# Three sets of logits made at earlier slots of TensorE's round

### What does this kernel compute?

```python
def _top_p_attention(X, W1, W2, W3):
    q = X @ W1.T @ W2.T
    k = X @ W3.T
    logits = q @ k.T / TAU
    probs = jax.nn.softmax(logits, axis=-1)
    idx = jnp.argsort(-probs, axis=-1)
    sp = jnp.take_along_axis(probs, idx, axis=-1)
    cs = jnp.cumsum(sp, axis=-1)
    keep_sorted = cs - sp < TOP_P
    ...
    A = probs * mask
    return A / jnp.maximum(A.sum(-1, keepdims=True), 1e-12)
...
for n in range(STEPS):
    A = _top_p_attention(Xa, W1, W2, W3)
    Xf = R @ Xf
    Xa = A @ Xa
    Z = Z + Xf @ U1[n].T + Xa @ U2[n].T
```

### Which lines change?

The first tile's two halves of pair `g+2` are made at slots 6 and 10 of TensorE's round in place of 8 and 13, and the second tile's first half at slot 13 in place of 15. The second tile's last half stays at slot 1 of the next round, between `products` and `rows_r`. No other engine's order changes.

```diff
                 for g in range(NP + 2 + n):
                     for s in range(16):
-                        if g + 2 < NP and s == 8:
+                        if g + 2 < NP and s == 6:
                             logits(n, g + 2, 0, 0)
+                        if g + 2 < NP and s == 10:
+                            logits(n, g + 2, 0, 1)
                         if g + 2 < NP and s == 13:
-                            logits(n, g + 2, 0, 1)
-                        if g + 2 < NP and s == 15:
                             logits(n, g + 2, 1, 0)
                         if chunk(n, g, s + 2):
                             turns(*chunk(n, g, s + 2))
```

### What did one profiled run look like?

How to read it: one execution, slowest core, us unless ns; L and a number is a source line. 1 busy time by engine, 2 the same in 40 slices (tenths; PEclk the granted TensorE clock), 3 DMA queues, 4 the chain that set the end, 5 groups by cost and what they waited for, 6 DMA issues and landing times.

```text
span 2551.3 us, 44283 instructions
## 1 busy us (share of the span) xinstructions
PE 2041.6 (80%) x15407; PEld 1788.0 (70%) x15407; DVE 2050.3 (80%) x3882; ACT 1852.5 (73%) x2915; POOL 772.4 (30%) x1545
## 2 busy tenths in 40 slices
PE   6389999999899993487887786868488882899898
PEld 3168877888787891276776676767377881888888
DVE  4798888888888803988798888888988744999996
ACT  3978888788877637999877797878389621666665
POOL 3243233232433202433444343423244301111110
PEclk9689999999999996699988898989799895999999
DMA  3012222222222341022333332332133336455451
GB/s 95 4 53 91 95 93 90 83 95 92 86 91 89 101 134 27 4 87 75 74 58 77 73 82 59 68 86 62 35 79 83 104 79 202 178 196 186 176 198 57
DMA packets 77104, 235.89 MB, mean 92 GB/s; under 512 B 11424, under 2 KB 56352, under 8 KB 56352
## 3 DMA queue, kind: packets, MB, share of 16 engines
q1 hardware_dynamic: 76080, 232.50, 30.5%
q10 hardware_dynamic: 752, 0.16, 0.0%
HBM read 220.30 MB, written 12.34 MB: 91 GB/s over the span
## 4 chain that ended last, share of the span: by engine, by line
PE 33%; DVE 23%; ACT 18%; issue 11%; DVEq 9%; ACTq 3%; DMA 2%; SPq 0%; POOL 0%; POOLq 0%
PE ps_lg L1506 5%; PE ps_tp L1550 4%; PE ps_r L1560 4%; PE ps_r L1575 4%; PE ps_a L1575 4%; ACT unread L782 4%; PE ps_a L1560 4%; ACT e_ring L749 3%; DVE cand L1172 3%; DVEq L1418 3%; DVE e_ring L1408 3%; DVE w_buf L1165 3%; DVE e_ring L1087 3%; DVEq L1234 2%; PE ps_r L1710 2%
## 5 line engine op out<-in xcount | busy, mean ns | idle before, releaser
L854 ACT COPY at_ring<-ps_tp 128x512 f32<-128x512 f32 x512 | 288.8, 579 | 296.2 <-PE ps_tp L1550 291.7
L1506 PE MATMUL ps_lg<-k_t,q_cur 64*128 64x512 f32 x1024 | 291.5, 693 | 195.4 <-DVE e_ring L1087 188.9
L782 ACT ACTIVATE unread<-e_ring,minus,rate 128x4096 uint8<-128x4096 f32 x108 | 410.6, 3802 | 4.6
L1550 PE MATMUL ps_tp<-ident,e_ring 128*128 128x128 f32 x1728 | 280.8, 288 | 114.4 <-ACT at_ring L854 114.1
L1087 DVE TENSOR_SCALAR_CACHE_REDUCE e_ring<-ps_lg 128x2048 f32<-128x2048 f32 x108 | 247.5, 2292 | 122.5 <-PE ps_lg L1506 118.3
L1172 DVE MAX8 cand<-w_buf 128x8 f32<-128x256 f32 x1024 | 340.1, 411 | 0.1
L1550 PEld LDWEIGHTS ps_tp<-ident,e_ring 128*128 128x128 f32 x1728 | 207.4, 147 | 184.3 <-ACT at_ring L854 137.3
L573 POOL TENSOR_SCALAR tgt<-zrow 128x1 f32<-128x1 f32 x64 | 128.5, 2008 | 609.4 <-ACT e_ring L749 487.2
L1506 PEld LDWEIGHTS ps_lg<-k_t,q_cur 64*128 64x128 f32 x1024 | 98.4, 206 | 299.0 <-DVE e_ring L1087 194.4
L1165 DVE SCALAR_TENSOR_TENSOR w_buf<-e_ring,hi 128x4096 f32<-128x4096 f32 x54 | 242.2, 4485 | 68.5 <-ACT hi L845 60.4
L1291 DVE SCALAR_TENSOR_TENSOR e_ring<-e_ring,vst 128x4096 f32<-128x4096 f32 x43 | 191.3, 4482 | 20.7 <-issue 20.7
(11 more groups left out here) (363 smaller groups left out, 4897.1 us busy)
## 6 DMA issues: line engine op xcount, KB each, us to landing
adj_ring<-in_adjt SPq DMA_DIRECT2D x128, 1024.0 KB, 5.1
e_ring<-in_adj SPq DMA_DIRECT2D x16, 2048.0 KB, 7.9
adj_ring<-in_adj SPq DMA_DIRECT2D x16, 2048.0 KB, 7.6
q_cur<-q_scratch SPq DMA_DIRECT2D x64, 64.0 KB, 2.5
e_ring<-in_x SPq DMA_DIRECT2D x4, 512.0 KB, 6.8
z_scratch<-z_out SPq DMA_DIRECT2D x16, 128.0 KB, 1.8
k_t<-z_scratch SPq DMA_DIRECT2D x16, 128.0 KB, 2.1
k_t<-in_x SPq DMA_DIRECT2D x16, 128.0 KB, 2.3
```

The costliest lines, as they stand in the source:

```text
L782: sc.activation(unread[:], exps_of(T), (ACT.Relu, ACT.Sign)[kind], bias=minus1[:], scale=rate[:, k:k + 1], accum_out=sums[:, k, kind:kind ...
L854: sc.copy(at_ring[:, i % 4, :], ps_tp[:, use % 2, :]).then_inc(tp_out, 1)
L1506: mm = t_.matmul(ps_lg[:, u, 512 * c:512 * c + 512], q_cur[rows, g % 2, P * j:P * j + P], k_t[rows, col:col + 512], start=True, stop=True)
L1550: mm = t_.transpose(bank[:, P * i:P * i + P], exps_of(T)[:, P * blk:P * blk + P], ident[:])
```

### How fast was the old version?

| | |
|---|---|
| time, median of 3 runs | 2550.34 us (2546.19 to 2557.63) |
| profiled execution: its time, its span | 2553.14 us, 2551.3 us |
| TensorE busy | 2041.6 us (80%) |
| VectorE busy | 2050.3 us (80%) |
| ScalarE busy | 1852.5 us (73%) |
| GpSimd busy | 772.4 us (30%) |
| granted TensorE clock, mean | 0.911 of full |

### What happened to the run time?

Change in run time: +2.4%.

| | before | after |
|---|---|---|
| time, median | 2550.69 us (4 runs, 2546.19 to 2557.63) | 2614.17 us (4 runs, 2605.89 to 2615.84) |
| ratio, 95% interval | | 1.024 (1.0208 to 1.0272) |
| profiled execution: its time, its span | 2553.14 us, 2551.3 us | 2605.89 us, 2604.1 us |
| granted TensorE clock, mean | 0.911 | 0.906 |

The change made the kernel slower by 63.5 us. The profiled execution of after is the fastest of its four, so the two traces account for 52.8 us of that.

A forecast was written before the change was run, and what follows sets the result against it. The prediction took a loop between the engines, VectorE's copies and TensorE's in-order slots with ScalarE's work between, to pace the kernel. First step 0, rounds in time -22 us, late rounds +38 us: +16 us, 2566 us, range 2530 to 2600.

The forecast's parts named there:

- Late rounds: Second step, VectorE late after its long last pass: slots 10 to 12 come after TensorE's wait, 6 us each, some 38 us.
- Rounds in time: Second step, VectorE in time: moved sets fit into TensorE's waits before slots 6 and 10, about 2.5 us saved, 9 rounds, 22 us.
- First step: VectorE's 5.66 us wait for the slot 13 set goes, but it then waits for slot 1's set: no gain, no loss.
- The strongest way to the other side: Late rounds are made up behind the wait, since ScalarE has slack; the 22 us saving stands nearly alone, giving 2530 us.

### Why was the prediction wrong in size?

TensorE makes a pair's four sets of logits at fixed slots of its round, and each set waits until VectorE has copied the one before. The main cause of the measured outcome: the second set, moved from slot 13 to slot 10, makes TensorE stop for VectorE's first copy three slots earlier, so that the work of slots 10 to 12, TensorE's and ScalarE's, runs after that copy and no longer before it. Moved alone, this set made the kernel 77.5 us slower, more than the 63.5 us of the whole change. It costs most in a late round, one that begins while VectorE is still on the long last pass of the pair before. In one such round TensorE stood 18.34 us before the set, and for most of it the next transposes waited for nothing but their turn: ScalarE had made its last copy by 1462.25 and then stood 16.47 us waiting for them, to 1481.84. No matmul of slot 10 started before the logits ahead of it. The Trainium skill, "TensorE: Matmul & The Clock Gate", Part 2, Step-by-step, says that only weight loads are pulled ahead and that matmuls stay in program order; the trace agrees.

Point by point, with the forecast of 2566 us (+16) against 2614.17 us measured:

- **Late rounds, forecast +38 us.** I had it that where VectorE takes its long last pass, TensorE would stop before slot 10 and no longer before slot 13, at about 6 us for each of 6 or 7 pairs. The mechanism held: seven pairs took the long way, and the six rounds after such a pair in the main part of the second step took 445.4 us in place of 402.4, 7.2 us each. In them VectorE waited 23.9 us for the fourth sets and 19.2 us for ScalarE's borders, together 43.1, where before it waited for neither. With the long pass left out of the kernel, the move of the second set cost 18.3 us and no longer 77.5. That the size came near is in part luck: I had worked the 6 us out from no row, and part of the fourth sets' lateness is a wait for a load of the adjacency that I had not seen (11.5 us of TensorE's time in the six rounds).
- **Rounds in time, forecast -22 us. This step failed.** I counted 9 rounds at 2.5 us each. In the same part of the second step the 6 rounds that do not follow a long pass gained 5.1 us together. The set moved from slot 8 to slot 6 did fit into a wait for ScalarE, and alone it made the kernel 11.0 us faster, with 1.7 to 2.0 us in four of these six rounds and next to nothing in the others. The rest of the saving, from the 3.01 us that TensorE waited for ScalarE before slot 10, did not come. The slot 10 set has to wait for VectorE's first copy, and in four of these rounds TensorE stood 1.1 to 3.1 us for that copy. With the second set alone at slot 10, the six rounds gained 2.0 us (412.5 for 414.5).
- **First step, forecast 0 us. This step failed as well.** The stretch of 12 rounds grew by 16.0 us. I saw that VectorE's wait of about 5.5 us would move from the second set to the fourth, and took the move as free. VectorE's waits for the second sets fell by 51.3 us, but those for the fourth rose by 57.7 and those for the third by 8.6. Two things came with the move. The first round of the stretch, in which VectorE had waited for no set before, grew by 6.9 us: work that TensorE had done ahead of VectorE's first copy came after it there too (380 matmuls inside the round for 358). In the other eleven TensorE no longer waited 2.4 to 2.7 us for ScalarE before slot 10 but 2.7 to 3.2 us for VectorE's copy, 38.6 us in the whole stretch where before it waited for no copy at all, while VectorE waited 59.7 us for the fourth sets: each engine now waits for the other once a round. At full granted clock such a round took 52.1 to 52.5 us in place of 51.4 to 52.1, and seven of the eleven ran below full clock in place of five, at 1.5 to 3 us more. With the fourth set made at slot 15 of the same round, TensorE waited for no copy there and the same stretch took 622.3 us, under the 625.8 us of before. That the late fourth set carries the first step's loss is shown by this; how the eleven rounds' 9.1 us split is an estimate (0.4 us a round at full clock, some 4.6 us, and the rest the clock's), and with the long pass left out the same move of the second set cost this stretch only 7.5 us.

By the traces, the three terms are about +43, -5 and +16 us, together 54 us; the two profiled executions differ by 52.8 us. The medians differ by 63.5 us, and the other 10.7 us are not in that pair of executions. Of the 47.5 us between forecast and measurement, the first step makes 16, the rounds in time 17 and the late rounds 5. The strongest way to the other side that I had named, that ScalarE has slack and late rounds are made up behind the wait, fell: in a late round ScalarE stood 16.47 us for TensorE's slot 10, and its probes of the second tile began after VectorE's first copy.

### What carries over to other kernels?

An engine that runs its work in a fixed order pays for a wait with all that stands behind it. So put an instruction that waits for another engine after the work that needs nothing from it, and fill with early work only the gaps that a third engine leaves: here moving one set into such a gap gave 11.0 us, and moving another ahead of ready work cost 77.5. Judge such a move in the rounds where the other engine is late, and look for a loop that the move closes: when a wait of about the same length turns up at a later place, add up all waits of the stretch before calling the move free.

### What did the runs show of the hardware?

TensorE's granted clock was low behind its long stop. These stretches of after hold the first set after the wait of 18.34 us, a later one, and the wait itself:

```profile
1477.63:1481.15 3.52, 3.52 (x9) 1.19 (x9) 3.52 (x1) 0.00 (x0) 0.00 (x0) 0.54 0.00 0
1489.12:1491.03 1.91, 1.91 (x9) 0.68 (x8) 1.66 (x6) 1.91 (x2) 1.61 (x8) 1.00 2.00 39
1459.30:1477.60 18.30, 0.00 (x0) 0.00 (x0) 17.59 (x23) 5.72 (x13) 5.85 (x9) 0.62 0.00 0
```

With no matmul in the wait the granted clock was 0.54 in the set after it, near the lower of the two levels (1.2 GHz), and the set took 3.58 us; at 1.00 (2.4 GHz) a later set took 1.99 us. The Trainium skill ("TensorE: Matmul & The Clock Gate", Part 1, What's actually happening) says that the clock is gated by how busy the array has lately been; the trace agrees. In this round it is no part of the loss, as before's set after its shorter wait was as slow (3.78 us). In the first step, by the rows, it is a part. There the slot 10 sets of the 12 rounds, each after a stop of 2.66 to 6.28 us, took 33.2 us, eight of them 2.41 to 3.79 us at a granted clock of 0.50 to 0.80, where before all second sets ran at 1.99 us. The four rounds in which the set took 1.99 us are the four at full clock, 52.1 to 52.5 us long, and the other eight took 53.7 to 55.2 us. A stop is not the only thing behind a low clock: before, five of the rounds ran at 0.97 with no wait for VectorE in them.

I had not expected the adjacency's DMA to turn up. Its half-tile buffer comes free at the end of slot 11 and is needed again at slot 0, and TensorE's wait stood between them before. In the round shown 13.8 us are left from the end of slot 11's products to slot 0's (1485.65 to 1499.48), where before there were 24.4 (1439.87 to 1464.24), and TensorE waited 2.15 us for the load, which is part of the 8.8 us by which the fourth set came later. Over the 12 rounds of the second step such waits of TensorE went from 1.4 to 17.1 us, 11.5 of them in the six rounds after a long pass, and on the page's chain of work that ended last DMA has 7% where before it had 2%. The load comes late because the stop moves the release of its buffer behind itself, so it is a part of the same cost; no run holds it apart.
